# Context attention in 64x64 pieces with router scores folded in, and 32-row scores in two 16-head stages

**Profiler page.** One profiled execution on the slowest core, in us unless ns is written; L12 is line 12 of the kernel. 1 busy time (PEld: TensorE's weight loads), 2 busy tenths in 40 slices (PEclk: granted clock), 3 DMA queues, 4 the chain that ended last, 5 costly groups with the idle time before them and its releaser, 6 DMA issues. The chain is left out here.

```text
span 2096.0 us, 71959 instructions
## 1 busy us (share of the span) xinstructions
PE 1763.5 (84%) x28673; PEld 1453.5 (69%) x28675; DVE 1516.9 (72%) x3043; ACT 1001.4 (48%) x2007; POOL 1336.3 (64%) x1074
## 2 busy tenths in 40 slices
PE   4999997999997534598999999999996679827776
PEld 3777775777776523487888888888885579426665
DVE  6988885777776751688888887887886967565444
ACT  3677774677774451133434434434343632424443
POOL 3677774777775525376877777777774246018887
PEclk9999998999998757799999999999999889959999
DMA  9000000000001412200000000000000141502221
GB/s 234 28 1 0 0 0 8 17 17 14 15 14 49 119 28 37 72 3 1 0 0 0 0 0 0 0 0 0 0 0 21 57 135 40 161 13 64 66 66 50
DMA packets 102030, 69.76 MB, mean 33 GB/s; under 512 B 11838, under 2 KB 95296, under 8 KB 101552
## 3 DMA queue, kind: packets, MB, share of 16 engines
q1 hardware_dynamic: 89840, 51.87, 8.7%
q0 software_dynamic: 8496, 15.61, 3.0%
q10 hardware_dynamic: 3600, 1.01, 0.2%
HBM read 45.39 MB, written 23.53 MB: 33 GB/s over the span
## 5 line engine op out<-in xcount | busy, mean ns | idle before, releaser
L1341 POOL TENSOR_TENSOR wa_rot<-wa_rot,wa_cross 128x1024 f32<-128x1024 f32 x128 | 302.6, 2364 | 123.8 <-DVE wa_cross L1516 123.8
L1513 DVE TENSOR_TENSOR wa_rot<-wa_ps_qk,cos 128x1024 f32<-128x1024 f32 x128 | 155.8, 1217 | 60.2 <-PE wa_ps_qk L1386 59.8
L1485 ACT COPY wa_pt<-wa_ps_svt 128x1024 f32<-128x1024 f32 x64 | 64.8, 1012 | 272.5 <-PE wa_ps_svt L1422 272.5
L331 POOL TENSOR_TENSOR sa_sd<-sa_sd,sa_mx 128x1024 f32<-128x1024 f32 x64 | 121.8, 1902 | 94.3 <-DVE sa_mx L525 94.3
L331 POOL TENSOR_TENSOR ca_sd<-ca_sd,ca_mx 128x1024 f32<-128x1024 f32 x64 | 121.7, 1902 | 72.4 <-DVE ca_mx L525 72.4
L1347 POOL TENSOR_TENSOR wa_sd<-wa_sd,wa_mx 128x1024 f32<-128x1024 f32 x64 | 121.7, 1902 | 71.7 <-DVE wa_mx L1529 71.7
L1386 PE MATMUL wa_ps_qk<-wa_xt,l_wq 128*128 128x128 f32 x1024 | 132.9, 284 | 4.8 <-DVE wa_cross L1516 0.9
L1386 PE MATMUL wa_ps_qk<-wa_xt,l_wk 128*128 128x128 f32 x1024 | 134.3, 285 | 2.9 <-DVE wa_cross L1516 2.9
L1446 PE MATMUL wa_ps_o<-l_wo,wa_ot 128*128 128x128 f32 x1024 | 126.9, 278 | 9.1 <-ACT wa_ot L1491 9.1
L1386 PEld LDWEIGHTS wa_ps_qk<-wa_xt,l_wq 128*128 128x128 f32 x1024 | 120.7, 194 | 12.6 <-issue 9.7
L1446 PEld LDWEIGHTS wa_ps_o<-l_wo,wa_ot 128*128 128x128 f32 x1024 | 121.1, 194 | 9.7 <-ACT wa_ot L1491 9.7
(11 more groups left out here) (324 smaller groups left out, 4976.3 us busy)
## 6 DMA issues: line engine op xcount, KB each, us to landing
x_res<-in_x_dram SPq DMA_DIRECT2D x16, 256.0 KB, 7.1
ca_ctx_t<-in_ctx_t_dram SPq DMA_DIRECT2D x64, 64.0 KB, 1.8
x_dram<-x_res SPq DMA_DIRECT2D x16, 256.0 KB, 2.3
xn_dram<-c_xn SPq DMA_DIRECT2D x16, 256.0 KB, 2.8
x_res<-x_dram SPq DMA_DIRECT2D x16, 256.0 KB, 5.4
cs_ctx_t<-in_ctx_t_dram SPq DMA_DIRECT2D x16, 256.0 KB, 2.8
l_ffn<-in_f_w_dram SPq DMA_DIRECT2D x2, 2048.0 KB, 11.0
cm_ctx<-in_ctx_dram SPq DMA_DIRECT2D x16, 256.0 KB, 2.7
```

Source lines behind the costliest of these rows:

```text
L331: pool.tensor_tensor(sd[:, v % 4], sd[:, v % 4], mx[:, v % 4].unsqueeze(2).to_broadcast([P, H0, SEQ]), ALU.subtract).then_inc(sub_ready, 1)
L1341: pool.tensor_tensor(rot[n][:, v % 2], rot[n][:, v % 2], cross[n][:], ALU.add)\
L1513: dve.tensor_tensor(rot[n][:, v % 2].rearrange("p f j t -> p (f j) t"), src.rearrange("p f j t -> p (f j) t"), bc(k.cos[:], 1, 2 * QUADS), ...
```

**Timings so far.**

| | before |
|---|---|
| PE (TensorE) busy | 1763.5 us, 84% |
| PEld (its weight loads) | 1453.5 us, 69% |
| DVE (VectorE) | 1516.9 us, 72% |
| ACT (ScalarE) | 1001.4 us, 48% |
| POOL (GpSimd) | 1336.3 us, 64% |
| instructions | 71959 |
| HBM read, written | 45.39 MB, 23.53 MB |

**Reference program.**

```python
x = x + L0_attn(_layernorm(x))            # 16 heads of 8, scores times a decay
x = x + L0_xattn(_layernorm(x), ctx, ctx, mask)   # 16 heads, 4 key groups
x = x + L0_ffn(_layernorm(x))             # 8 experts, 2 chosen
x = x + L1_attn(_layernorm(x))            # 16 heads of 64, rotary
x = x + L1_xattn(_layernorm(x), ctx)
x = x + L1_ffn(_layernorm(x))             # 8 experts, 1 chosen

# L1_xattn: c = normalised x of one sequence (64x128), q = its ctx (64x128)
cq = jnp.einsum('bcd,bqd,d->bcq', c, q, w_cq) + b_cq
s = (c @ w_c + b_c)[:, :, None] + (q @ w_q + b_q)[:, None, :] + cq
a = jax.nn.softmax(s, axis=2)
c2q_att = jnp.einsum('bcq,bqd->bcd', a, q)
b_att = jax.nn.softmax(jnp.max(s, axis=2), axis=1)
q2c_att = jnp.einsum('bc,bcd->bd', b_att, c)[:, None, :]
z = jnp.concatenate([c, c2q_att, c * c2q_att, c * q2c_att], axis=-1) @ W_l.T + b_l

# L1_ffn
scores = jnp.einsum('bsh,he->bse', x, wr) + br
expert_id = jnp.argmax(scores, axis=-1)
```

**Modification.** In the 16-head stages the queries of four heads are no longer masked into two 64-row halves: each of four groups of four heads is a product over 32 rows, into a PSUM bank of its own. The transposes of the probabilities write into two of these four banks, so scores, the first half of their reading (`half_taken`), transposes and the copy (`pt_ready`) now take turns there. The stages of a step are spread over 8 steps instead of 6.

```diff
-        ps_s = ps("ps_s", [P, H0, SEQ])
-        ps_pt = ps("ps_pt", [P, PAIRS, P])
+        ps_st = ps("ps_st", [P, 4, 512])
+        s_ps = ps_st[:, :, 0:GRP * SEQ]
+        pt_ps = ps_st[:, 0:2].rearrange("p b (n t) -> p (b n) t", t=P)
             def scores(t, v):
                 pe.wait_ge(q_ready, t + 1)
                 pe.wait_ge(km_ready, t + 1)
+                if late(t, 3):
+                    pe.wait_ge(pt_ready, t - 2)
                 if late(t, 1):
                     pe.wait_ge(s_taken, t)
-                        g, of = 2 * pair + odd, slice(pair * SEQ, (pair + 1) * SEQ)
-                            mm = pe.matmul(ps_s[rows, GRP * g:GRP * g + GRP], qm[of, v % 2, odd, rows],
-                                           km[of, v % 2, :, rows], start=True, stop=True)
+                for g in range(H0 // GRP):
+                    of = slice(g * GRP * D0, (g + 1) * GRP * D0)
+                    for b in range(2):
+                        rows = slice(b * SEQ, (b + 1) * SEQ)
+                        mm = pe.matmul(s_ps[rows, g], q_sb[of, v % 2, rows], km[of, v % 2, :, rows],
+                                       start=True, stop=True)
             def p_transpose(t, v):
                 pe.wait_ge(p_ready, t + 1)
-                if late(t, 1):
+                if has(t + 2, NT):
+                    pe.wait_ge(half_taken, t + 3)
+                else:
                     pe.wait_ge(pt_ready, t)
-                for stage, behind in ((scores, 2), (o_transpose, 6), (p_transpose, 4), (x_transpose, 0), (values, 5),
-                                      (out_project, 6), (project, 0)):
+                for stage, behind in ((scores, 4), (project, 2), (o_transpose, 8), (x_transpose, 1), (p_transpose, 6),
+                                      (out_project, 8), (values, 7)):
# DVE, self attention
-                    dve.tensor_tensor(sd[:, v % 4], ps_s[:], bc(k.decay[:], 1, H0), ALU.mult).then_inc(s_taken, 1)
+                    dve.tensor_tensor(by_group[:, 0:2], s_ps[:, 0:2], decays, ALU.mult).then_inc(half_taken, 1)
+                    dve.tensor_tensor(by_group[:, 2:4], s_ps[:, 2:4], decays, ALU.mult).then_inc(s_taken, 1)
```

```diff
+            def own_product(t, v):
+                pool.wait_ge(x_added, t + 1)
...
+                pool.tensor_tensor(own_prod[:, v % 2], k.x_res[:, t], k.l1_wc[:], ALU.mult).then_inc(own_made, 1)
+            def own_sum(t, v):
+                dve.wait_ge(own_made, t + 1)
+                dve.tensor_reduce(k.own_raw[:, bass.ds(t, 1)], own_prod[:, v % 2], AX.X, ALU.add).then_inc(own_ready, 1)
```

```diff
-                    pe.matmul(ps_s[v][:], k.neg_ident[:], bc(k.other_seq[:], 1, GROUP), start=True, stop=True)
-                    for n in range(GROUP):
-                        mm = pe.matmul(ps_s[v][:, n], cs[:, v, n], ctx_t[:, v, n], start=False, stop=True,
-                                       skip_group_check=True)
+                for n in range(GROUP):
+                    for b in range(2):
+                        of = slice(b * SEQ, (b + 1) * SEQ)
+                        mm = pe.matmul(s_ps[g % 2][of, n], cs[:, g % 2, n, of], ctx_t[:, g % 2, n, of], start=True, stop=True)
+                act.copy(k.xt_all[:, rows(g)].rearrange("p n c -> p (n c)"), ps_x[g % 2][:]).then_inc(xt_ready, 1)
# token_weights
+            sp.dma_start(k.w_dram, e[:].rearrange("n b s -> n (b s)")).then_inc(w_stored, 16)
+            sp.wait_ge(w_stored, 16)
```

```diff
+            def mix(g):
...
+                    pe.matmul(out[:, 0:P + 2 * NE], k.xt_all[:, g * GROUP + n], k.l1_wl[:, 0], start=True, stop=True)
+                    for f in range(1, 4):
+                        mm = pe.matmul(out[:, 0:P + NE], feat[:, g % 2, f - 1, n], k.l1_wl[:, f, 0:P + NE],
+                                       start=False, stop=True, skip_group_check=True)
+                pool.tensor_tensor(prod[:, g % 2], k.xt_all[:, rows(g)], w_rows[:, g % BUFS], ALU.mult)\
+                    .then_inc(prod_ready, 1)
+            for i in range(NG + 2):      # DVE
+                if i >= 2:
+                    residual(i - 2)
+                    sums(i - 2)
+                if k.first_groups <= i + 1 < NG:
+                    add_up(i + 1)
+                if i < NG:
+                    by_mean(i)
```

```diff
-        router(nc, k, "r1", f1_rw, f1_rb, k.xx_dram[:, :, P:2 * P], k.xx_dram[:, :, 0:P])
-        chosen_slots(nc, k, "c1", 1, slots, None)
+        chosen_slots(nc, k, "c1", 1, slots, None, k.xx_dram[:, :, P:2 * P])
```

More of the change, by code:

```diff
@@ L351, in step @@
             def step(i, u):
-                for stage, behind in ((split_heads, 1), (add_bias, 6), (subtract_max, 2)):
+                for stage, behind in ((split_heads, 3), (add_bias, 8), (subtract_max, 4)):
                     if has(i - behind, NT):
@@ L489, in step @@
             def step(i, u):
-                for stage, behind in ((kv_copy, 1), (normalise, 0), (o_copy, 6), (x_copy, 0), (p_copy, 4),
-                                      (exponential, 3)):
+                for stage, behind in ((exponential, 5), (o_copy, 8), (x_copy, 1), (kv_copy, 2), (p_copy, 6),
+                                      (normalise, 0)):
                     if cross and stage is o_copy:
@@ L563, in make_mask @@
                                          scalar=0.0, in1=bc(k.future[:], 1, 4), op0=ALU.is_equal, op1=ALU.max)
+            if not cross:
+                dve.tensor_scalar(decay_all[:], bc(k.decay[:], 1, GRP), 1.0, None, ALU.mult).then_inc(decay_ready, 1)
+                dve.wait_ge(decay_ready, 1)
             rest = LoadedStats(dve, k, rest_st, (rest_sums, rest_ready, rest_newton), 1, 16)
             def step(i, u):
-                for stage, behind in ((softmax, 2), (divide, 5), (split_groups, 0), (residual, 6), (sums, 6)):
+                for stage, behind in ((softmax, 4), (residual, 8), (sums, 8), (q_copy, 2), (divide, 7)):
                     if has(i - behind, NT):
@@ L1553, in step @@
             def step(i, u):
-                for stage, behind in ((rotate(0), 1), (residual, 4), (mask, 2), (maximum, 2), (rotate(1), 1), (add_up, 2)):
+                for stage, behind in ((rotate(0), 1), (residual, 4), (own_sum, 5), (mask, 2), (maximum, 2), (rotate(1), 1),
+                                      (add_up, 2)):
                     if has(i - behind, NT):
@@ L1574, in sb, with banks @@
             return c.enter_context(nc.sbuf_tensor(f"cs_{n}", shape, dt))
+        def banks(n):
+            return [c.enter_context(nc.psum_tensor(f"cs_{n}{u}", [P, 512], F32)) for u in range(2)]
         new_sem = c.enter_context(stage_semaphores(nc))
@@ L1596, in context_scores, with rows @@
         nc.scalar.preload_act_table(ACT.Exp)
         block = c.enter_context(nc.Block())
+        def rows(g):
+            return slice(g * GROUP, (g + 1) * GROUP)
         @block.sync
         def _(sp):
-            def step(g, u):
-                if late(g, 2):
+            for g in range(NG):
+                if g >= 2:
                     sp.wait_ge(s_made, g - 1)
-                sp.dma_start(ctx_t[:, u], k.in_ctx_t[group(g)].rearrange("n p c -> p n c")).then_inc(ctx_loaded[u], 16)
-            group_pipeline(sp, NT, step, 0)
+                sp.dma_start(ctx_t[:, g % 2], k.in_ctx_t[rows(g)].rearrange("n p c -> p n c"))\
+                    .then_inc(ctx_loaded[g % 2], 16)
@@ new lines, in _ @@
+            pool.tensor_tensor(k.ln_std[:], k.ln_var[:], k.ln_scale[:], ALU.mult)
+            pool.tensor_tensor(own[:], k.own_raw[:], k.ln_scale[:], ALU.mult).then_inc(own_scaled, 1)
+            pool.memset(k.token_w[:], 0.0)
+            for g in range(NG):
+                pool.wait_ge(xt_ready, g + 1)
+                if g >= 2:
+                    pool.wait_ge(s_made, g - 1)
+                pool.tensor_scalar(cs[:, g % 2], k.xt_all[:, rows(g)], k.l1_wcq[:], k.l1_wq_col[:], ALU.mult, ALU.add)\
+                    .then_inc(cs_ready, 1)
@@ L1651, in _, with x_transpose, scores @@
-            group_pipeline(pe, NT, step, 3)
+            def x_transpose(g):
+                pe.wait_ge(xn_ready, g + 1)
+                if g >= 2:
+                    pe.wait_ge(xt_ready, g - 1)
+                for n in range(GROUP):
+                    xn_of = k.xn_first[:, g, n] if g < k.first_groups else xn[:, g % 2, n]
+                    mm = pe.transpose(ps_x[g % 2][:, n * P:(n + 1) * P], xn_of, k.ident[:])
+                mm.then_inc(xt_made, 1)
+            def scores(g):
+                pe.wait_ge(cs_ready, g + 1)
+                pe.wait_ge(ctx_loaded[g % 2], 16 * (g // 2 + 1))
+                if g >= 2:
+                    pe.wait_ge(e_ready, g - 1)
+                for n in range(GROUP):
+                    for b in range(2):
+                        of = slice(b * SEQ, (b + 1) * SEQ)
+                        mm = pe.matmul(s_ps[g % 2][of, n], cs[:, g % 2, n, of], ctx_t[:, g % 2, n, of], start=True, stop=True)
+                mm.then_inc(s_made, 1)
@@ new lines, in att_transpose, with folds @@
```

(204 more changed lines are left out.)

472 lines of the change are left out of this document (154 added, 318 removed).

**Outcome.** The kernel now needs 3.4% less time.

The changed kernel took 2031.03 us (median of four runs, 2026.53 to 2035.77) against 2104.3 us: a ratio of 0.9655, 95% interval 0.9638 to 0.9673, 73 us less. The forecast was 1996 us, from 1964 to 2030, so the direction held and the size did not: 107.5 us were counted on and 73 came. The profiled execution has a span of 2026.4 us.

The account below looks back on a forecast made before the run. TensorE was taken to set the pace, except in the context attention's score stage (VectorE and ScalarE). 38 + 21 + 55 - 2.5 - 2 - 2 = 107.5 us off 2104.3 gave 1996 us, 8 times in 10 between 1964 and 2030.

Parts of the forecast that it names:

- 38 us from shorter scores in the 16-head stages: Both 16-head stages: eight 32-row score pieces in flight save 29 us each; after deductions 38 us for both.
- the loop through the shared banks: 16-head stages: scores, half of masking, transposes, copy take turns; over 1.1 us more a tile ends near 2175 us; slower 0.03.
- the 20 us that were deducted for three things together: 16-head stages: lag steps, VectorE close behind TensorE and the bank loop take back part of 29 us a stage, leaving 38.
- The score stage, forecast -21: Context attention's score stage: 16 groups and a start take 53 us, so 21 us saved.
- ScalarE's lead: Score stage: ScalarE's exponentials with two copies lead at about 2.9 us a group, against VectorE's some 2.2 us.
- Weights, mix and routing, forecast -52.5: Context attention: mix and routing fall from 143 to about 88 us, 55 saved; weights' store and wait add 2.5 us.
- 64 were counted: Mix: the final product stays, a little wider, 64 us against 59.6 us.
- 12 us were counted: Mix: start and end together take 12 us of its about 88 us.
- priced at 2.5 us: Between score stage and mix: the token weights' store and its wait add 2.5 us.
- The products with w_c: Wide attention: own products hide behind TensorE, at a cost of 2 us.
- The slot stage was put 2 us longer: Slot stage: normalising now done beside the slot lists may cost 2 us there.

**Why the prediction was wrong.**

**The main cause of the measured outcome.** The rebuilt context attention. With the old 16-head stages put back and only this part kept, the kernel took 2037.0 us against 2104.59 before, so it brings 67.6 of the 73 us (the runs of either kernel spread over 8 to 9 us). Dropping the separate routing stage is 36.6 us of it, measured by putting the stage back (2067.62 against 2031.03 us); the score stage is 29 us shorter by the borders of the two traces; which of its edits did that, no run separates. These stages follow one another with blocks between them, so what a stage loses the kernel loses.

**The step that failed: 38 us from shorter scores in the 16-head stages.** The forecast took TensorE's saving, 0.45 us a tile, times 128 tiles, and deducted a third for lags, VectorE and the loop through the shared banks. The saving itself was sized well: a tile's scores fell from 1.09 to 0.69 us of TensorE. What they are worth in this order was measured too: with 64-row scores but the new banks and order the kernel took 2072.75 us, 41.7 more. But that new order costs 36 us by itself (2072.75 against 2037.0 us with the old stages), so some 6 us remain; the borders of the traces say 4. To give four row groups a bank each, scores take four banks, and the transposes had to move into two of them. That closed a ring: scores, TensorE's own projections behind them, transposes, ScalarE's copy, next scores, 4.36 us a tile in the cross attention, of which TensorE idles 0.26. With the wait for the copy moved behind half of the scores the kernel took 2009.59 us, 21.4 less, and the cross attention's maxima ran over 259.2 instead of 273.4 us. The forecast named a loop through these banks, and as the way to a slower kernel. In its sum the loop had only a share of the 20 us that were deducted for three things together, and it alone cost 21.4; it was also drawn with half of the masking as a link, which in the tile read it is not. The Trainium skill, TensorEngine Tiling (Array Packing), section "Gotcha 1: PSUM Pressure", says that row tiles write to different banks and cannot access one bank at the same time. The changed kernel keeps to this, and no run here breaks it. The Trainium skill, TensorEngine Tiling (Array Packing), section "PSUM Bottleneck", says that the copy out of PSUM may become the bottleneck once tiling has made TensorE faster. With this the trace agrees: the copy of 1.01 us ends as TensorE runs out of other work, and the next scores start 0.26 us later.

**What is left of that step.** 36 us of cost less 21 for the ring leave about 15 (an estimate, as the two were measured with scores of different length). In the self attention TensorE's other work grew: comparing two steady tiles by the starts of its weight loads, output product and values took 1.56 us together against 1.26, while the scores fell from 1.03 to 0.65. Over 64 tiles this growth is an estimated 19 us, of which the transposes, 0.10 us a tile quicker, give 6 back. Why the products grew was not isolated. The two extra steps of lag show at the ends of the stages: the maxima ran over 295.4 and 273.4 us in the two stages against 301.2 and 276.0 before, 8.4 us less, but the projection stage starts only 3.7 us earlier, so filling and draining took 4.7 us more. The masking in four instructions, 1.41 us where one took 1.22, was no link of the ring in the tile read: its first half, which the transposes need, ended before TensorE's projections did. Transposes in banks of their own were not tried: the scores take four banks and the stage's other tensors four more.

**The score stage, forecast -21, came -29: a term too large.** The forecast had ScalarE set the pace, at 2.9 us a group, and added the reads of the exponentials' sums (about 0.2 us each) to the exponentials. They overlap the next one: in the trace after, exponentials start 0.29 us apart, so ScalarE needs about 1.2 us for a group's four, not 2. With its two copies, 0.60 and about 0.38 us, that is 2.2 us, no more than was counted for VectorE. The stage then ran at 2.25 us a group (divisions from 1623.6 to 1657.4 us in 15 steps), with the two engines equally busy, and ScalarE's lead did not come. The overlap could have been read from the trace of before, where exponentials of 0.36 us start 0.34 us apart, at 1684.81 and 1685.15 us.

**Weights, mix and routing, forecast -52.5, came -41.9.** The routing stage gave its whole length, 36.6 us. The mix cost 10 us more than counted. TensorE's work in it was sized nearly right, 65.8 us for the last product where 64 were counted and 12.0 us for the values where 10 were, and the groups took 4.8 us instead of 4.6. The rest lies at its ends, where 12 us were counted with no row behind them. The first product waits until 1672.0 us although the weights are made at 1662.0: the 32 KB store of the weights, priced at 2.5 us, took 5.4 to land while 4 MB of expert weights were arriving, and the context load behind it came on top. With the expert loads issued later the store took 1.8 us and the mix began 3.6 us earlier, but the mix gave this back (2029.09 us). So the late start is measured, but that it makes the mix end later is not shown, and how the 10 us divide stays open.

**Small terms.** The products with w_c, moved into the wide attention, were put at 2 us. In the six traces of kernels with this edit the wide attention lasts 761.1 to 766.3 us against 761.4 before; a few us at most. The slot stage was put 2 us longer for the normalising done beside it. It got 1.9 us longer, 43.8 to 45.7 us, but not for that reason: with the normalising taken out it still lasted 45.5 us.

**The range.** It ended at 2030 us, and the time was 2031.03. With the 38 us of the 16-head stages gone and all else as counted the sum is 2034 us, so the range left out the case in which this one term comes to nothing. That this sum is so near the measured time is in part luck: the 8 us gained in the score stage and the 10.6 us missed behind it nearly cancel. That case could have been seen in the trace of before: about 0.7 us of scores, half of a 1.22 us masking, 1.0 us of transposes and 1.0 us of copy make 3.3 us, the projections that TensorE's order puts between scores and transposes take longer than the masking beside them, and four hand-overs come on top, against tiles of 4.4 us.

**What to carry to other kernels.**

When a faster step is bought with a shared buffer, write down the ring of waits that the sharing closes, with the work that each engine's order puts between them, and add up its latencies before pricing the step: here shorter scores were worth 42 us and the sharing and order around them cost 36. If a wait guards only a part of a buffer, do the work that needs the other part first: that one move gave 21 us. A stage that runs between two barriers is worth its whole length when it is folded into its neighbour, here 36.6 us.

**What the runs showed of the hardware.**

Two things that had not been expected. A read of an accumulated sum on ScalarE (216 ns each) does not lengthen a row of exponentials by its own length: four exponentials of 324 ns with their reads start 0.29 us apart in the kernel after. And a small store is held up by large loads of the same queue: 32 KB landed in 5.4 us with 4 MB of loads under way and in 1.8 us without, in one trace each.

```profile
1655.75 0.32 ACT L1621 ACTIVATE cs_e<-cs_s,cs_neg_mx 128x64 f32<-128x64 f32 x1
1655.96 0.20 ACT L1621 ACTIVATION_READ_ACCUMULATOR cs_e<-cs_s,cs_neg_mx 128x1 f32 x1
1656.05 0.31 ACT L1621 ACTIVATE cs_e<-cs_s,cs_neg_mx 128x64 f32<-128x64 f32 x1
```

These three rows, in order of time from the score stage after, show the overlap: the second exponential starts 0.11 us before the read ahead of it ends.
